# Cross-attention and mixture of experts: routing weights through DRAM, q as one float32 matmul, and an order for each engine

## The diff under test

- One list for all engines becomes one per engine (PE_ORDER, ACT_ORDER, DVE_ORDER, POOL_ORDER, SP_ORDER), and PE_ORDER names the PSUM bank of each step. The denominators of attention move from bank 7 to one of the six banks.
- q is one float32 matmul of `wq_sb` and the transposed x; the split of wq and of the transposed x goes.
- `sel` and its matmuls go. The weights are transposed without a split (16 rows), written to a DRAM scratch, and read back in four groups of pairs (1, 1, 2 and 4), each row to 64 partitions of `spread` in SBUF, two reads per group.
- VectorE multiplies by `spread`; its two products of a pair (`hid_u`, `hid`) are steps of their own. The buffers of silu and hid_u become three deep.
- The attention result and the output are written over `x_sb`, so `x2` and `y_sb` go; the scratch for the unsplit gate and up weights shares memory with `hid` and `hid_u`. The load of x for batch 1 is issued ahead of the mask's. The warm-up is 24 matmuls of 256 columns, not 18 of 512.

```diff
-WARM = 18
+WARM = 24
+PE_ORDER = """
+            v2@0 k0@1 k1@2 xt0@3 k2@4 k3@5 q0@3 v1@2 v3@4 v0@5 place_q0@3 place_q0@2 place_q0@4
...
...
-        sel = sb("sel", [P, E, F], F32R)
-        comb_st = sb("comb_st", [P, T, P], F32R)
-        comb_t = sb("comb_t", [P, B * S], F32R)
-        silu = sb("silu", [P, 2, S])
-        hid_u = sb("hid_u", [P, 2, S])
-        hid = sb("hid", [P, 3, S])
-        y_sb = sb("y_sb", [P, 2, T, D])
+        comb_t = sb("comb_t", [E, 2, S])
+        weights = nc.dram_tensor("weights", [B, E, S], F32).ap()
+        spread = sb("spread", [P, NP, S])
+        silu = sb("silu", [P, NS, S])
+        hid_u = sb("hid_u", [P, NS, S])
+        hid = sb("hid", [P, NS, S])
...
+            def put_weights(b):
+                sp.wait_ge(comb_t_ready, ACT_N["comb", b, 0])
+                sp.dma_start(weights[b], comb_t[:, b % 2]).then_inc(weights_put[b], 16)
+
+            def spread_weights(b, i):
+                first, end = SPREADS[i]
+                if i == 0:
+                    sp.wait_ge(weights_put[b], 16)
+                if b > 0:
+                    sp.wait_ge(hid_ready, (b - 1) * NU + end + 1)
+                for a in range(2):
+                    rows = weights[b].rearrange("(p a) s -> a p s", a=2)[a, first:end]
+                    sp.dma_start(spread[a * F:(a + 1) * F, first:end], rows.unsqueeze(0).to_broadcast([F, end - first, S]))\
+                        .then_inc(spread_landed[i], 16)
...
-                    nc.vector.tensor_tensor(hid[:, u % 3, tok], bank("spread", n, p)[:, tok], hid_u[:, u % 2, tok],
-                                            ALU.mult).then_inc(hid_ready, 1)
+                        dve.wait_ge(spread_landed[spread_of[part - 1]], 32 * (b + 1))
+                        nc.vector.tensor_tensor(hid[:, u % NS, tok], spread[:, part - 1, tok],
+                                                hid_u[:, u % NS, tok], ALU.mult).then_inc(hid_ready, 1)
...
-                    nc.tensor.matmul(ps[:], sel[:, 2 * p - 2:2 * p].rearrange("p e f -> p (e f)"),
-                                     comb_t[:, tok], start=True, stop=True).then_inc(ready, 1)
...
-                    nc.tensor.matmul(ps[:, 0:S], wq_hi[:], xt_hi[:], start=True, stop=False)
-                    nc.tensor.matmul(ps[:, 0:S], wq_lo[:], xt_hi[:], start=False, stop=False)
-                    pe.wait_ge(xt_lo_ready, b + 1)
-                    nc.tensor.matmul(ps[:, 0:S], wq_hi[:], xt_lo[:], start=False, stop=True).then_inc(ready, 1)
+                    nc.tensor.matmul(ps[:, 0:S], wq_sb[:], xt[:, b % 2], start=True, stop=True).then_inc(q_ps, 1)
```

More of the change, by code:

```diff
@@ new lines, with steps @@
+POOL_ORDER = """
+            place0 root0 place1 place2 place3 root1 k_bd1 k_bd2 k_bd0*4 k_bd1 x_bo1 x_bo0 k_bd1*2
+            k_bd3 k_bd2 k_bd3 k_bd2*2 split_gate0 split_up0 k_bd3*2 root2 root3 x_bo2 x_bo3 midroot0
+            midroot1 midroot2 midroot3
+            """
+SP_ORDER = "put0 spread0*4 store0 put1 spread1*4 store1 put2 spread2*4 put3 spread3 store2 spread3*3 store3"
+def steps(order):
+    seen, plan = {}, []
+    for word in order.split():
+        word, _, bank = word.partition("@")
+        word, _, times = word.partition("*")
+        kind, b = word[:-1], int(word[-1])
+        for _ in range(int(times or 1)):
+            part = seen.get((kind, b), 0)
+            seen[kind, b] = part + 1
+            plan.append((kind, b, part, int(bank) if bank else None))
+    return plan
@@ L19, in build, with counts @@
+def counts(plan):
+    seen, count = {}, {}
+    for kind, b, part, _ in plan:
+        seen[kind] = seen.get(kind, 0) + 1
+        count[kind, b, part] = seen[kind]
+    return count
 def build(nc, x, ctx_t, wq, bq, wk, wv, wo, bo, router_t, router_bias, up, gate, down,
-          sh_gate_t, sh_up_t, sh_down_t, consts, v_mask_c, out, wv_rows):
+          sh_gate_t, sh_up_t, sh_down_t, consts, v_mask_c, out, C1):
     B, S, D = x.shape
@@ L38, in build @@
     NU = NP + 1
+    NPB = 8
+    NS = 3
+    SPREADS = [(0, 1), (1, 2), (2, 4), (4, 8)]
+    spread_of = [i for i, (first, end) in enumerate(SPREADS) for _ in range(first, end)]
     SCALE = float(HD) ** -0.5
-    assert D == P and GK == KC[-1][1] and 2 * F == P and HG * HD == QUAD
+    assert D == P and 2 * F == P and HG * HD == QUAD
+    PE_PLAN, ACT_PLAN, DVE_PLAN, POOL_PLAN = (steps(o) for o in (PE_ORDER, ACT_ORDER, DVE_ORDER, POOL_ORDER))
+    PE_N, ACT_N, DVE_N, POOL_N = (counts(p) for p in (PE_PLAN, ACT_PLAN, DVE_PLAN, POOL_PLAN))
     ctx = ExitStack()
@@ L131, in build @@
         ld_x0 = [sem("ld_x0_tiles01"), sem("ld_x0_tiles23")]
-        warm_ready = sem("warm_ready")
[L133 to L140, removed]
+        k_ps = sem("k_ps")
+        v_ps = sem("v_ps")
+        xt_ps = sem("xt_ps")
+        q_ps = sem("q_ps")
+        place_ps = sem("place_ps")
+        sq_ps = sem("sq_ps")
+        max_ps = sem("max_ps")
+        st_ps = sem("st_ps")
+        weighed = sem("weighed")
+        den_t_ps = sem("den_t_ps")
+        inv_ps = sem("inv_ps")
+        wo_ps = sem("wo_ps")
+        x2t_ps = sem("x2t_ps")
+        router_ps = sem("router_ps")
+        comb_ps = sem("comb_ps")
+        gate_ps = sem("gate_ps")
+        up_ps = sem("up_ps")
+        down_done = sem("down_done")
+        ctx_rep_ready = sem("ctx_rep_ready")
+        k_hi_ready = sem("k_hi_ready")
+        xt_ready = sem("xt_ready")
+        q_hi_ready = sem("q_hi_ready")
+        q_placed = sem("q_placed")
+        q_max_ready = sem("q_max_ready")
+        exp_done = sem("exp_done")
+        den_copied = sem("den_copied")
+        inv_t_ready = sem("inv_t_ready")
+        x2t_hi_ready = sem("x2t_hi_ready")
+        gap_exp_ready = sem("gap_exp_ready")
+        comb_t_ready = sem("comb_t_ready")
+        gate_hi_ready = sem("gate_hi_ready")
+        up_hi_ready = sem("up_hi_ready")
+        silu_done = sem("silu_done")
+        dve_step = sem("dve_step")
+        warm_ready = sem("warm_ready")
         rw_split = sem("rw_split")
-        k_hi_ready = sem("k_hi_ready")
-        k_st_ready = sem("k_st_ready")
-        k_bd_ready = sem("k_bd_ready")
+        k_lo_ready = sem("k_lo_ready")
         v_bd_ready = sem("v_bd_ready")
@@ L202, in build @@
[L202 to L245, removed]
@@ L265, in build @@
[L265 to L268, removed]
+        zeroed = sem("zeroed")
+        place_ready = sem("place_ready")
+        var_ready = [sem("var1_ready"), sem("var2_ready")]
+        rstd_ready = [sem("rstd1_ready"), sem("rstd2_ready")]
+        k_bd_ready = sem("k_bd_ready")
@@ new lines, in build, with normalised, released @@
+        x_bo_ready = sem("x_bo_ready")
+        gate_lo_ready = sem("gate_lo_ready")
+        up_lo_ready = sem("up_lo_ready")
+        weights_put = [sem(f"weights_put{b}") for b in range(B)]
+        spread_landed = [sem(f"spread_landed{i}") for i in range(len(SPREADS))]
+        out_done = sem("out_done")
+        LAST = B * NU - 1
+        def normalised(b):
+            return xn_ready[0], DVE_N["norm", b, 0]
+        def released(kind, b, part):
+            if kind == "up":
+                if part == 0:
+                    return hid_ready, b * NU + 1
+                return hid_u_done, b * NP + part + (b * NU + part == LAST)
+            if kind == "k":
+                return k_lo_ready, DVE_N["k", b, 0]
+            if kind == "v":
+                return v_bd_ready, DVE_N["v", b, 0]
+            if kind == "xt":
+                return xt_ready, ACT_N["xt", b, 0]
+            if kind == "q":
+                return q_lo_ready, DVE_N["q", b, 0]
+            if kind == "place_q":
+                return q_placed, ACT_N["place_q", b, part]
+            if kind == "sq":
+                return max_done, DVE_N["sq", b, part]
+            if kind == "max":
+                return q_max_ready, G * ACT_N["max", b, 0]
+            if kind == "st":
+                return exp_done, ACT_N["st", b, part]
+            if kind in ("weigh", "weigh_den"):
+                return den_copied, ACT_N["den_copy", b, 0]
+            if kind == "den":
+                return den_inv_ready, DVE_N["den", b, 0]
+            if kind == "inv":
+                return inv_t_ready, ACT_N["inv", b, 0]
+            if kind == "wo":
+                return x2_ready, DVE_N["wo", b, 0]
+            if kind == "x2t":
+                return x2t_lo_ready, DVE_N["x2t", b, 0]
+            if kind == "router":
+                return router_read, DVE_N["route", b, 0]
+            if kind == "comb":
+                return comb_t_ready, ACT_N["comb", b, 0]
+            if kind == "gate":
+                return silu_done, b * NU + part + 1
+            assert kind == "spread"
+            return hid_ready, b * NU + part + 2
@@ L270, in shares, with bank @@
+        bank_of, before, last_on = {}, {}, [None] * 6
+        for kind, b, part, k in PE_PLAN:
+            if k is not None:
+                bank_of[kind, b, part] = banks[k]
+                before[kind, b, part] = last_on[k]
```

(172 more changed lines are left out.)

595 lines of the change are left out of this document (274 added, 321 removed).

## The program it belongs to

```python
# x: (4, 512, 128), y: (4, 77, 96)
h = layernorm(x)
q, k, v = h @ wq + bq, y @ wk + bk, y @ wv + bv          # 16 heads of 8
scores = einsum('bhqd,bhkd->bhqk', q, k) / sqrt(8)
x = x + (softmax(scores) @ v) @ wo + bo

f = layernorm(x)
s, i = top_k(f @ router_w.T + router_bias, 2)
combine = scatter(i, softmax(s))                          # (tokens, 16), two entries not zero
hidden = silu(f @ gate_proj[e]) * (f @ up_proj[e])        # all 16 experts
x = x + sum_e combine[:, e] * (hidden @ down_proj[e]) + (silu(f @ sh_gate.T) * (f @ sh_up.T)) @ sh_down.T
```

## The kernel as it stood

| what | value |
| --- | --- |
| median of 3 runs | 192.65 us (192.38 to 192.85) |
| profiled execution: its own time | 192.42 us |
| profiled execution: span of instructions | 190.6 us |
| granted TensorE clock, mean | 0.989 |
| busy PE / DVE / ACT / POOL | 179.8 / 136.9 / 93.8 / 36.0 us |
| chain that ended last, by engine | PE 84%, DVE 10%, ACT 2%, issue 2%, POOL 1% |
| DMA | 5.00 MB, 9.0% of 16 engines on the main queue |

### Its profile

How to read it: one execution, slowest core, us unless ns; L and a number is a source line. 1 busy time by engine, 2 the same in 40 slices (tenths; PEclk the granted TensorE clock), 3 DMA queues, 4 the chain that set the end, 5 groups by cost and what they waited for, 6 DMA issues and landing times.

```text
span 190.6 us, 3128 instructions
## 1 busy us (share of the span) xinstructions
PE 179.8 (94%) x1094; PEld 136.8 (72%) x1094; DVE 136.9 (72%) x388; ACT 93.8 (49%) x162; POOL 36.0 (19%) x59
## 2 busy tenths in 40 slices
PE   6949899959989999999999999999999999999993
PEld 5717584426546889889555989887379888989883
DVE  3579997695567899997642999977028968853853
ACT  3237389639856331249868122497562234532220
POOL 4659601960320004402000000500000200000000
PEclk9999999996999999999999999999999999999999
DMA  5996000000000000000100000000100000010001
GB/s 150 255 224 156 2 3 0 0 2 0 5 0 0 0 3 2 0 0 3 55 0 0 3 0 0 2 3 2 55 0 3 0 0 3 0 57 0 3 0 55
DMA packets 11409, 5.00 MB, mean 26 GB/s; under 512 B 4913, under 2 KB 11281, under 8 KB 11393
## 3 DMA queue, kind: packets, MB, share of 16 engines
q1 hardware_dynamic: 10736, 4.24, 9.0%
q10 hardware_dynamic: 656, 0.56, 1.0%
HBM read 3.74 MB, written 1.05 MB: 25 GB/s over the span
## 4 chain that ended last, share of the span: by engine, by line
PE 84%; DVE 10%; ACT 2%; issue 2%; POOL 1%; DVEq 0%
PE bank L706 17%; PE bank L792 10%; PE bank L682 9%; PE bank L684 9%; PE bank L683 9%; PE bank L671 6%; PE bank L775 6%; PE bank L690 4%; PE bank L763 4%; PE bank L713 3%; DVE neg_max L556 3%; DVE xn L485 3%; PE bank L807 2%; ACT q_st L419 1%; PE bank L755 1%
## 5 line engine op out<-in xcount | busy, mean ns | idle before, releaser
L455 ACT ACTIVATE silu<-bank 128x512 f32<-128x512 f32 x36 | 21.5, 598 | 50.0 <-PE bank L684 47.3
L706 PEld LDWEIGHTS bank<-wd_sb,hid 128*128 128x128 f32 x288 | 35.8, 191 | 1.7 <-issue 0.2
L706 PE MATMUL bank<-wd_sb,hid 128*128 128x128 f32 x288 | 36.5, 275 | 0.0
L505 DVE TENSOR_TENSOR hid_u<-bank,silu 128x512 f32<-128x512 f32 (+1 forms) x33 | 22.1, 669 | 13.8 <-PE bank L684 12.6
L556 DVE TENSOR_REDUCE neg_max<-bank 128x4 f32<-128x308 f32 x64 | 26.7, 466 | 7.1 <-PE bank L763 7.1
L428 ACT ACTIVATE probs<-bank 102x512 f32<-102x512 f32 (+1 forms) x48 | 25.6, 608 | 8.8 <-PE bank L775 5.9
L510 DVE TENSOR_TENSOR hid<-bank,hid_u 128x512 f32<-128x512 f32 (+1 forms) x33 | 22.3, 675 | 1.1
L319 POOL TENSOR_SCALAR var_eps<-mean_var 128x4 f32<-128x4 f32 x8 | 1.8, 228 | 103.0 <-DVE mean_var L475 103.0
L775 PE MATMUL bank<-q_st,k_bd 128*102 128x512 f32 (+1 forms) x48 | 17.6, 437 | 0.5 <-ACT q_st L419 0.5
L763 PE MATMUL bank<-k_bd,q_st 128*128 128x308 f32 x64 | 16.4, 323 | 0.2
L682 PE MATMUL bank<-x2t_hi,wg_hi 128*128 128x512 f32 x36 | 16.4, 456 | 0.0
(11 more groups left out here) (110 smaller groups left out, 297.5 us busy)
## 6 DMA issues: line engine op xcount, KB each, us to landing
x_sb<-in_x SPq DMA_DIRECT2D x3, 256.0 KB, 6.1
out_y<-y_sb SPq DMA_DIRECT2D x3, 256.0 KB, 2.3
wg_sb<-in_gate SPq DMA_DIRECT2D x1, 512.0 KB, 4.7
wu_sb<-in_up SPq DMA_DIRECT2D x1, 512.0 KB, 4.5
wd_sb<-in_down SPq DMA_DIRECT2D x1, 512.0 KB, 4.1
out_y<-y_sb SPq DMA_DIRECT2D x2, 128.0 KB, 1.9
wk_sb<-in_wk ACTq DMA_DIRECT2D x1, 224.0 KB, 4.8
v_mask<-in_v_mask SPq DMA_DIRECT2D x1, 192.0 KB, 5.4
```

Source lines behind the costliest of these rows:

```text
L455: nc.scalar.activation(silu[:, u % 2], bank("gate", b, g)[:], ACT.Silu).then_inc(silu_done, 1)
L505: nc.vector.tensor_tensor(hid_u[:, u % 2, tok], bank("up", n, p)[:, tok], silu[:, u % 2, tok], ALU.mult).then_inc(hid_u_done, 1)
L706: ins = nc.tensor.matmul(acc_of(n, t)[:, t * D:(t + 1) * D], hid[:, u % 3, t * P:(t + 1) * P], wd_sb[:, p], start=(p == 0 and first), stop ...
```

## Expected

The prediction took TensorE to bound the kernel from about 60 us on and summed 192.65 - 7.6 + 0.6 - 3 + 0.5 = 183.2 us. It forecast 182.5 us, as the orders might give more, range 177 to 188.5.

## Measured

Faster: a run takes 3.0% less time than it did.

The changed kernel takes 188.09 us (median of 4 runs, 187.66 to 188.48) against 192.72 us (192.38 to 192.85, 4 runs). The ratio is 0.970, 95% interval 0.964 to 0.977: 4.6 us faster, less than half of the 10.2 us forecast. The profiled execution took 188.48 us, its span is 186.6 us, its mean granted clock 0.982.

A forecast was written before the change was run, and what follows sets the result against it.

The forecast's parts named there:

- What bounds the kernel: From about 60 us on: TensorE, busy in every microsecond at 60 to 80 us, while VectorE has 1.2 us to spare.
- A selection matmul is worth its slot of 0.24 us, 7.6 us in all: TensorE's chain, eight pairs in four batches: removing 32 selection matmuls, each holding 0.24 us, takes 7.6 us off.
- q as one float32 matmul costs 0.6 us more: TensorE's q: one float32 matmul (0.87 us) replaces three float32r (0.71 us), 0.6 us more over four batches.
- Own orders give 3 us before 60 us: Before 60 us, where TensorE isn't full: an order per engine fills some waits, 3 us less, the least certain term.
- The way through DRAM is mostly hidden, 0.5 us: Weights written and read back, about 5 to 6 us, mostly hidden by other VectorE work; 0.5 us lost, last batch.
- The way to the slower side: Every batch: reads landing in 6.1 us stall VectorE about 3 us, then TensorE, 12 us in all, 198 us; slower 0.11.

## Review

### Why the prediction was right in its direction and missed the size

The kernel became 4.6 us faster (192.72 to 188.09 us, ratio 0.970, interval 0.964 to 0.977), where 182.5 us was forecast in a range of 177 to 188.5 us, at whose upper edge the time lies. The faster time comes from the 32 selection matmuls that are gone: with 32 matmuls of the same length put into the changed kernel it took 194.10 us, 1.005 of the kernel before. The largest cause of the gap to the forecast is a collision of GpSimd and VectorE at 23 to 28 us that the new GpSimd list brings in; with one wait added that keeps them apart, the kernel takes 182.70 us.

**What bounds the kernel.** The forecast said TensorE, from 60 us on. The trace agrees: at 60 to 140 us of the changed kernel TensorE is busy in every microsecond. But busy all the time is not full all the time, as the next step shows. The matmuls taken out do give a gain by themselves: with the selection alone left out of the kernel before, the span fell from 190.6 to 186.5 us, by 4.1 us. That the whole change moved it by 4.0 us is a coincidence of several terms, which are added up below.

**A selection matmul is worth its slot of 0.24 us, 7.6 us in all.** This step failed in size. The slots went (7.5 us, counted in the trace by the usual distance from one matmul to the next), but time that no slot fills came back for them. In the kernel before without the selection, such time grew by 2.9 us between 60 and 150 us; in the changed kernel by 2.5 us. In the other direction, 32 matmuls of the same length put into the changed kernel cost 6.6 us of span, not 7.5. In both cases the slot was more than what its removal gave or its addition cost: of 7.5 us taken from the kernel before, 3.4 us came back. For 0.9 us of them the trace names what TensorE waited for, VectorE's product; the rest was not traced to a place.

**q as one float32 matmul costs 0.6 us more.** This was right: two pieces in 0.86 us, where 0.87 us was estimated and three float32r matmuls take 0.71 us.

**Own orders give 3 us before 60 us.** The time in which TensorE waits or runs slowly (the time passed less the slots of its matmuls) falls from 21.0 to 18.7 us there, by 2.3 us. That this is near the estimate is luck, as it is what two large terms leave: with one wait added that ends a collision of GpSimd and VectorE it falls to 14.2 us, 6.8 us less than before, and the collision takes 4.5 us of that. GpSimd's two subtractions of 2.6 us each (the low parts of the gate and up weights) now stand where VectorE places the maxima of batch 0. VectorE's two short instructions, which read and write SBUF, take 2.30 and 2.56 us; with GpSimd's work behind them they take 0.18 and 0.22 us. TensorE stood 3.9 us for them (24.7 to 28.6 us), and its granted clock was 0.5, the 1.2 GHz level, from 27.6 to 34.5 us; four transposes took 1.09 us in it and 0.44 us outside. With GpSimd made to wait for the maxima, the kernel took 182.70 us, 5.4 us less, at a mean clock of 1.000. The Trainium skill, "SBUF — State Buffer", section "Who interferes with whom", states that VectorE and GpSimd share one pair of SBUF ports as an exclusive lock, which the first to issue holds for its whole instruction, that a cast can ask for it, that an operation with two SBUF inputs contends with a GpSimd instruction that reads SBUF, and that on trn2 a reduction never contends. The trace agrees: each of the two starts after a GpSimd instruction did (by 0.36 and 0.12 us) and ends within 0.1 us of that one's end, and with the wait added the reductions from PSUM run beside GpSimd's same instructions, one every 0.39 us, as they do elsewhere. The kernel before had a smaller case of it, a cast of the maxima that took 1.72 us beside GpSimd's low part of the up weights, so the price could have been read ahead; the forecast did not ask what GpSimd does beside VectorE in the new lists. Three lines of timelines of the kernel before:

```profile
39.06 2.61 POOL L381 TENSOR_TENSOR wu_lo<-wu_sb,wu_hi 128x1152 fp32r<-128x1152 f32 x1 [0.29 <-ACT wu_hi L448]
```

```profile
39.99 1.72 DVE L567 CAST max_st<-neg_max 128x64 fp32r<-128x64 f32 x1
```

```profile
42.03 0.66 PE L671 MATMUL bank<-cst,max_st 128*128 128x128 f32 x4 [2.15 <-DVE max_st L568]
```

TensorE stood 2.15 us there, and from 43.0 to 46.4 us its clock was 0.5, in which 1.8 us passed beyond the slots of its matmuls. So up to 4.0 us of the 6.8 us are this older collision that the added wait ends too, and about 3 us, an estimate from these numbers, are left for the new orders, the warm-up and the loads, near the 3 us forecast. No run has the old order without its collision, so this split is not shown.

**The way through DRAM is mostly hidden, 0.5 us.** The shape was right, also that the last batch is where it shows; the term was 1.1 to 1.7 us. A read of 128 KB lands in 2.9 us (median), not 1.9 us, one of 512 KB in 7.5 us, and eight issues take SyncE 5.0 us. In the last batch the store of the batch before stands between the first and second group of reads; the last read is issued 7.6 us after the write and lands at 178.4 us. With the store behind the reads, TensorE's waiting and slow time after 150 us fell by 1.7 us and the kernel took 186.11 us, some of that by a shorter stretch of half clock (186.98 us, 1.1 us less than the changed kernel, in the execution with the same mean clock of 0.982). With the reads of three batches left out it took 186.27 us, no less than their order gives. The traffic by itself therefore costs nothing that shows.

**The way to the slower side.** Reads as slow as the first loads (6.1 us), a stand of 3 us in every batch and 198 us in the end were feared. Reads of 512 KB did land as late as that (7.5 us), but VectorE waited only 3.4 us for reads in all, three times, all in the last batch.

**The sum by the trace.** Slots of matmuls: 6.8 us less. Waits and slow time of TensorE: up to 60 us 2.3 us less, from 60 to 150 us 2.5 us more, from there on 2.6 us more, of which 1.7 us go with the order of store and reads. That gives 4.0 us, the spans' 190.6 less 186.6. What makes the remaining 0.9 us at the end, and which of the waits in the middle could be scheduled away, stays open.

### What to carry to other kernels

When all engines get new lists, look at each long GpSimd instruction for what VectorE does beside it in SBUF on the critical path: here one wait between them was worth more than the change itself (5.4 us against 4.6 us). Price the removal of a matmul from a packed TensorE as less than its slot: in the two orders tried here it was 55% (4.1 of 7.5 us) and 88% (6.6 of 7.5 us). For data through DRAM, look at what the issuing queue has between the write and the last read, not at bandwidth alone.

### What the runs showed of the hardware

- A VectorE instruction of 0.2 us lasted until a GpSimd instruction of 2.6 us ended (2.30 and 2.56 us), when both worked in SBUF; VectorE's reductions from PSUM were not slowed beside one (one every 0.39 us).
- TensorE's granted clock fell to 0.5, the 1.2 GHz level, in or just after its wait for the maxima, and how long it stayed there did not follow the wait: 6.8 us with a wait of 3.9 us (the changed kernel), 3.4 us with 4.0 us (reads left out), with 3.6 us (the store moved) and with 2.15 us (the kernel before). Without the wait it did not fall before the kernel's last 0.2 us.
- A product of VectorE with its factor in SBUF took as long as with it in PSUM: 0.68 us against 0.69 us (means of 31) for 128 x 512 float32.
- Each read of weights cost the queue of SyncE about 0.6 us to issue (eight in 4.99 us), the write of 32 KB 0.32 us; the last pair of 512 KB reads took up to 8.9 us to land behind the others.
